# Holding a queued matmul-plus-Silu piece back until the end of an attention chunk

## What was changed

The fc1 piece is marked as one that holds Silu. At four of the five places of a chunk, `drain_b` now stops when such a piece stands at the head of the queue; it is taken only at the fifth place, the chunk's end, and in the drains between super-blocks.

```diff
                                 func=AF.Silu, bias=b1_s[:, m:m + 1]),
                                reads=[yb, "b1_s"], writes=["y_fm"])
+                    fc1_item.has_silu = True
                     bq(fc1_item)
...
-        def drain_b(n):
+        def drain_b(n, silu_ok=True):
             for _ in range(min(n, len(B_QUEUE))):
+                if not silu_ok and getattr(B_QUEUE[0], "has_silu", False):
+                    return
                 B_QUEUE.pop(0)()
...
             elu_v(0)
-            drain_b(b3)
+            drain_b(b3, silu_ok=False)
...
-            drain_b(b3)
+            drain_b(b3, silu_ok=False)
             op("vector", lambda e: e.tensor_tensor(out=t2[:], in0=PS1[:, 0:1024], in1=qhat[:], op=ALU.mult),
...
                 if half == 0:
-                    drain_b(b3)
+                    drain_b(b3, silu_ok=False)
...
             state_update(0, prefix=False)
-            drain_b(b3)
+            drain_b(b3, silu_ok=False)
```

## What the kernel has to compute

```python
q, k, v = elu1(x @ Wq.T), elu1(x @ Wk.T), x @ Wv.T        # 16 heads of 64
S_t = sum_{i<=t} k_i v_i^T ;  n_t = sum_{i<=t} k_i        # running state
attn_t = (q_t S_t) / (q_t . n_t + 1e-8)
x1 = layernorm(x + attn @ Wo.T)
h  = layernorm(x1) * gamma + beta
y  = silu(h @ dequant(fc1) + b1)                          # 1024 -> 4096
z  = y @ dequant(fc2) + b2                                # 4096 -> 1024
out = layernorm(x1 + (x1 + 0.5 * z))
```

## Baseline

| | before |
|---|---|
| median of 2 runs | 3,389.25 us (3,362.46 to 3,416.05) |
| profiled execution, its own time | 3,359.31 us |
| its span, slowest core | 3,357.8 us (cores 3,332.1 to 3,357.8) |
| granted TensorE clock, mean of a core | 0.819 to 0.825 |
| PE busy (matmul) | 2,105.4 us, 63% |
| DVE busy | 1,240.9 us, 37% |
| ACT busy | 874.1 us, 26% |
| chain that ended last | PE 48%, DVE 17%, DMA 12%, ACT 11%, issue 7% |

### Its profile

One profiled execution on the slowest core, in us unless ns is written; L12 is line 12 of the kernel. 1 busy time (PEld: TensorE's weight loads), 2 busy tenths in 40 slices (PEclk: granted clock), 3 DMA queues, 4 the chain that ended last, 5 costly groups with the idle time before them and its releaser, 6 DMA issues.

```text
span 3357.8 us, 31083 instructions; the slowest of 8 cores (3332.1 to 3357.8 us)
## 1 busy us (share of the span) xinstructions
PE 2105.4 (63%) x11083; PEld 966.8 (29%) x11268; DVE 1240.9 (37%) x1724; ACT 874.1 (26%) x1162; POOL 65.0 (2%) x126
## 2 busy tenths in 40 slices
PE   1777775555675567556674667476747773776285
PEld 0333332222332233233232323233323331332132
DVE  0555563443324432433333432433253224224314
ACT  0222222223212321143114321422132223321421
POOL 1000000000000000000000000000000000000000
PEclk9888887666798688868896779688968887898698
DMA  9777762000133013211222113221222212230241
GB/s 185 182 220 211 216 184 65 7 4 7 29 103 100 7 29 91 72 45 32 54 75 79 31 41 89 77 55 29 79 76 54 60 50 76 54 79 26 75 112 64
DMA packets 171884, 262.17 MB, mean 78 GB/s; under 512 B 40659, under 2 KB 114387, under 8 KB 169684
## 3 DMA queue, kind: packets, MB, share of 16 engines
q1 hardware_dynamic: 154164, 201.38, 21.4%
q0 software_dynamic: 17568, 58.79, 7.9%
HBM read 251.82 MB, written 33.55 MB: 85 GB/s over the span
## 4 chain that ended last, share of the span: by engine, by line
PE 48%; DVE 17%; DMA 12%; ACT 11%; issue 7%; another core or an unknown queue 2%; SPq 1%; DVEq 0%; ACTq 0%; POOL 0%; POOLq 0%
PE PS L514 13%; PE PS L532 13%; PE PS L327 7%; PE PS L689 5%; DMA w1d<-wsl_a 5%; DMA w2d<-wsl_c 4%; PE PS L789 4%; DVE z_sb L543 3%; ACT h_fm L472 2%; DVE st_m L761 2%; DMA out<-out_s 2%; PE PS L756 1%; DVE t L799 1%; DVE r_sb L795 1%
## 5 line engine op out<-in xcount | busy, mean ns | idle before, releaser
L532 PE MATMUL PS<-w2r_a,y_fm 128*128 128x512 bf16 x978 | 271.6, 421 | 217.9 <-DVE z_sb L543 108.5
L327 PE MATMUL PS<-wqkv,x_fma 128*128 128x512 bf16 x1496 | 361.1, 398 | 23.3 <-DVE ksr_f L381 20.9
L689 PE MATMUL PS<-wqkv,x_fma 128*128 128x512 bf16 x505 | 178.8, 531 | 296.2 <-ACT x_fma L299 261.5
L543 DVE TENSOR_TENSOR z_sb<-PS,z_sb 128x1024 f32<-128x1024 f32 x96 | 117.4, 1223 | 538.9 <-PE PS L532 514.5
L520 ACT ACTIVATE y_fm<-PS,b_s 128x512 bf16<-128x512 f32 x256 | 176.0, 687 | 516.7 <-PE PS L514 498.5
L514 PE MATMUL PS<-h_fm,w1r_a 128*128 128x512 bf16 x1000 | 252.4, 409 | 60.8 <-ACT y_fm L520 36.1
L532 PE MATMUL PS<-w2r_b,y_fm 128*128 128x512 bf16 x1014 | 254.4, 394 | 0.5
L514 PE MATMUL PS<-h_fm,w1r_b 128*128 128x512 bf16 x1002 | 231.7, 388 | 7.9 <-DVE st_m L761 3.2
L327 PEld LDWEIGHTS PS<-wqkv,x_fma 128*128 128x128 bf16 x1536 | 154.5, 101 | 227.8 <-issue 66.5
L532 PEld LDWEIGHTS PS<-w2r_a,y_fm 128*128 128x128 bf16 x1024 | 99.7, 105 | 378.5 <-issue 302.9
L689 PEld LDWEIGHTS PS<-wqkv,x_fma 128*128 128x128 bf16 x512 | 63.4, 128 | 401.9 <-issue 386.4
(11 more groups left out here) (141 smaller groups left out, 2404.8 us busy)
## 6 DMA issues: line engine op xcount, KB each, us to landing
w2r_a<-w2d SPq DMA_DIRECT2D x32, 1024.0 KB, 5.8
w2r_b<-w2d SPq DMA_DIRECT2D x32, 1024.0 KB, 7.4
out<-out_s SPq DMA_DIRECT2D x32, 512.0 KB, 2.7
s1b_a<-fc1sb SPq DMA_DIRECT2D x4, 2048.0 KB, 10.5
s2b_a<-fc2sb SPq DMA_DIRECT2D x16, 512.0 KB, 8.3
s2b_b<-fc2sb SPq DMA_DIRECT2D x16, 512.0 KB, 4.1
g1a<-fc1q POOLq DMA_DIRECT2D x4, 2048.0 KB, 12.0
g2a<-fc2q POOLq DMA_DIRECT2D x16, 512.0 KB, 4.5
```

The lines of the kernel that those rows point to most:

```text
L327: op("tensor", lambda e, d=d, s=s, xfm=xfm: e.matmul(PS[g][:, 512 * s:512 * s + 512], xfm[:, 128 * d:128 * d + 128], wqkv[:, 3072 * d + D ...
L532: op("tensor", lambda e, m=m, s=s, rbuf=rbuf: e.matmul(PS0[:, 1024 + 512 * s:1536 + 512 * s], y_fm[:, 512 * (m % 8) + 128 * t: 512 * (m % ...
L543: op("vector", lambda e, t=t: e.tensor_tensor(out=z_sb[:, D * t:D * t + D], in0=PS0[:, 1024:2048], in1=z_sb[:, D * t:D * t + D], op=ALU.ad ...
L689: op("tensor", lambda e, d=d, s=s: e.matmul(PS1[:, 512 * s:512 * s + 512], x_fma[:, 128 * d:128 * d + 128], wqkv[:, 3072 * d + 512 * s: 30 ...
```

## On the chip

Change in run time: +2.3%.

The change made the kernel slower: 3,439.67 us (median) against 3,362.43 us, ratio 1.0226 with a 95% interval of 1.0215 to 1.0238. In some executions, whatever the kernel, the cores of one die or both show a lower granted clock and the time is longer; the ratios here leave these out. A span is the time of one core in the profiled execution; the median of the eight cores' spans is 3,423.0 us after and 3,345.5 us before.

A forecast was written before the change was run, and what follows sets the result against it. TensorE's order was taken to bound the second half. +20 us for the first four blocks and +70 to +75 for the last three gave +90 to +95 on about 3,360 us: 3,450 us, range 3,395 to 3,490.

The forecast's parts named there:

- Table loads: On ScalarE: hardly any of the 20 activation-table loads before Silu go, since a group of fc1 at a chunk's end needs one.
- The thinly filled blocks: First four super-blocks: moving fc1 and fc2 pieces out of chunks loses little, +5 us each, +20 us together.
- The densely filled blocks: Last three super-blocks, where filling pays: +24 us for one, similar for the block before, about +25 for the last.
- the price of 8.5 us for an fc1 at a chunk's end: At a chunk's end, fc1 runs 13.89 us, hides a 6.78 us wait and, with small additions, costs about 8.5 us.
- The stall of fc1 behind the norm: At a chunk's end, fc1's second half waits for Silu behind the layer norm, so it runs 13.89 us.
- The clock: Rival for the dummy matmuls: keeping TensorE busy in the second place's wait returns about 3 us per chunk, about 3,404 us.
- The opposite case: Pieces within chunks delay VectorE and ScalarE more than counted, and fc1 at the end hides the layer-norm wait: about 3,330 us.

## Afterwards

### Why the prediction was right, and where its sum was off

**The main cause.** The queue is first in, first out and stops at a held fc1. So the second place of a chunk, behind which TensorE waits some 6 us for qp_tm from VectorE, is left empty, and the pieces that used it or would have moved up go to places where they cost their full length. Opening this one place again brought the profiled execution from 3,431.3 to 3,373.8 us, 57 of the 72 us that lie between it and before's 3,359.3, by 9 to 12 us in each of the first six blocks (a block is four chunks with one queue of 44 pieces). Closing this place alone took the kernel before from 3,359.3 to between 3,406.5 and 3,411.2 us, while closing the fourth alone made it 0.7% faster (ratio 0.9927, 0.99 to 0.9953). The plainest evidence is one chunk that holds the same pieces in two of these kernels. With the second place open, an fc1 stood there and the chunk took 64.03 us; with the second place alone closed, that fc1 stood at the third and the chunk took 70.71 us. TensorE was busy for 42.2 us and the granted clock was 0.81 in both.

An fc1 at the second place lengthens a chunk by about 3 us (64.0 to 64.6 us against 60.8 to 62.2), where it takes 6.9 us in the dense stretch and 6.6 or more at a chunk's end. The rest of those 9 to 12 us per block must come from the fc2 pieces, which move up into chunks once the queue goes on; this is what is left by subtraction, not a measurement.

The second place is not the only one that costs: with the first closed alone, the last three blocks took some 23 us more.

**Slower, by 77 us.** Forecast was 3,450 us, in a range of 3,395 to 3,490; measured were 3,439.67, 2.3% above before. The direction and the reason held: a blocked fc1 blocks all behind it, and places stay empty. The forecast did not say that one place carries most of the loss; it priced chunks with and without pieces, and that was enough for the sum.

**Table loads do not matter here.** It was said that the loads hardly get fewer. They went from 41 to 39. With the second place opened they were 53, and the kernel was 57 us faster than with 39. The Trainium skill, "ScalarE: Activation LUTs", section "What ACT_TABLE_LOAD costs", gives about 1,283 ns for the load and 1,380 ns for a drain beside it. The trace agrees with the first (1,283 ns each); where a load stood in the norm's tail of a thinly filled block, the next wait grew from 6.78 to between 8.44 and 8.79 us, by 1.7 to 2.0 us and not by the sum of 2.7.

**The thinly filled blocks.** +5 us each was forecast for the first four; measured were +3.3, +7.1, +3.3 and +6.6, together 20.3 against 20. The step behind it was that four fc2 pieces cost 22 us in a chunk and about 20 in the dense stretch, so that little is lost by moving them. That held for the places they had before, the first four of a chunk. It need not hold for every place: with the second place open and the first, third and fourth closed, the fc2 pieces stood at the second to fifth, and these four blocks took 1,376.9 us, against 1,398.9 before and 1,419.2 with the change.

**The densely filled blocks: the mis-sized terms.** +24, +24 and +25 us were forecast for the last three; measured were +12.5, +18.6 and +21.4 on the slowest cores, so the sum was 93 in place of 72.8. The step that failed first is that the fifth block was called similar to the sixth. It had less to lose: before, 13 of its fc1 and fc2 pieces stood within chunks, and 16 of the sixth's; after the change there are 7 of each, and both blocks take 357.8 to 359.0 us. It lost 12.5 us on the slowest core and up to 19.6 us on others, less than 24 on all. The second is the price of 8.5 us for an fc1 at a chunk's end: when the chunk before ends so too, it is 54.42 - 47.79 = 6.6 us, since the wait for x_fma is then spared at the chunk's own start. For the sixth block the forecast had 146 us beyond three empty chunks, and 286.12 - 3 x 47.79 = 142.8 us were measured.

**The stall of fc1 behind the norm** was counted and netted out, and that held. Over the kernel the wait for Silu grew by 50.2 us and the wait for x_fma shrank by 42.0. With the second place opened again the wait for Silu was still 77.7 us of 86.8, though 57 us were regained. With the fourth place closed alone the fc1 at chunk ends rose from 2 to 11, and that kernel was faster.

**The clock is not it.** Sixteen unread matmuls in the empty wait brought the mean granted clock from 0.815 to 0.822 and the time of one such chunk from 61.24 to 61.25 us; the kernel stayed at 3,432 to 3,436 us. Over the whole kernel a matmul record takes 0.190 us on average before (2,105.4 us in 11,083 records) and after (2,139.7 us in 11,268). Holding the clock up to the output projection was not tried.

**The opposite case** was that pieces within chunks delay VectorE and ScalarE more than was counted, and that fc1 at the end hides the whole wait behind the layer norm. The second half did not come about: the wait for x_fma went from 273.9 to 231.9 us. But holding fc1 back does pay at one place: with the fourth closed alone the kernel took 3,340.5 us (median), against 3,365.3 for the kernel before beside it. Which of the pieces that then stand elsewhere gives the gain was not measured.

**What stays open.** The last block and the end took 21.4 us more with the change. Opening the second place gave back 0 to 11 us of it on seven cores and nothing on the slowest (593.8 us), so a good part has another source. There up to four pieces go to one place, so fc2 pieces run one behind the other at a chunk's start and fc1 in pairs at its end; this was not taken apart. Why closing the first place alone cost something is open in part: in one chunk of the sixth block an fc1 fell to the third place, and the chunk, with the same two fc1 and four fc2, took 84.81 us in place of 72.98.

### What to carry to other kernels

A filler costs what is left of it after the wait that it fills, so price each place by the length of a chunk with and without the piece; the same 32 matmuls cost about 3 us at one place and 6.6 to 6.9 at others. A condition at the head of a first-in, first-out queue holds back everything behind it: count what each place receives afterwards, and test the condition at one place at a time. The same condition can be right at one place and wrong at another: at four places it cost 2.3%, at the fourth alone it gained 0.7%. And a shorter wait in the profile is no gain in itself: what counts is whether needed work runs in it.

### What was not expected of the hardware

With dummy matmuls TensorE's wait for qp_tm was back at the total of before (97 us), with the time of after (3,432 to 3,436 us): the list of waits looked mended and nothing was. The granted clock that 4.80 us of dense matmuls raised showed in the transposes right behind them (1.00, 0.61 us in place of 1.01), and was lost again within the same chunk: after waits of 1.05, 1.25 and 1.48 us with small matmuls between them it was 0.50 in the second scores (1.03 us), and the output projection took 5.45 us, against 5.08 without the dummies.

Two runs of one order of issue can agree closely: the first four blocks of before took 340.8, 351.2, 355.0 and 351.9 us, and 340.9, 351.1, 355.0 and 351.9 us where only later blocks were changed. But single blocks jump by 3.4 or 7 us from core to core of one execution (the fifth block of before: 338.3, 341.9 and 345.3 us). So a difference of a few us in a block is to be read from several cores.
